# Attention steps of two score tiles, four shift matmuls at once, row scores in two pairs

## The chip, the cores and the metric

One Trainium2 chip, 8 cores. Each core runs the same program on its own sequence (one of the 8 batch rows). The metric is the device time of the slowest core, in microseconds, as the median of repeated runs.

## The reference

One pre-norm transformer layer: `x + attention(layernorm(x))`, then `x + ffn(layernorm(x))` with a shared expert and the two best of eight routed experts per token. The attention is what the change touches:

```python
b, s, d = x.shape                          # 8, 2048, 2048
q = (x @ wq + bq).reshape(b, s, 16, 128)   # 16 heads
k = (x @ wk + bk).reshape(b, s, 2, 128)    # 2 key/value groups
v = (x @ wv + bv).reshape(b, s, 2, 128)
...                                        # rotary embedding, q * 128 ** -0.5
scores = einsum('bqhd,bkhd->bhqk', q, k_exp) * 128 ** -0.5
attn = softmax(scores, axis=-1)
out = einsum('bhqk,bkhd->bqhd', attn, v_exp).reshape(b, s, d)
return out @ wo + bo
```

## The kernel before

Attention runs in 64 units: one head and 512 queries each, against 2048 keys. TensorE computes the scores twice. The row scores (queries on the partitions, 16 matmuls of 512 keys per unit, issued two units ahead into two PSUM banks, pb4 and pb5, in turn) are read by VectorE, which takes the maximum of each row; the key scores (keys on the partitions) go to the two PSUM tiles pp0 and pp1 of two banks each, get the negative row maximum added by shift matmuls of 32 contraction rows (the maximum is a bf16 value and its remainder, in two of the 32 rows), and are turned into exponentials by ScalarE. A row score n waits until the maximum of row score n-2 has been taken, since it overwrites its bank. The values matmuls (16 for each of four query tiles of 128) use the exponentials of the unit before. A unit is eight steps; in each, TensorE issues in this order two key scores, two shift matmuls, two row scores, and half of a query tile's values (eight matmuls).

Of the kernel before, what the change touches and what calls it, by code (L numbers as in the profile page):

```python
# [8 lines left out]
BF16 = mybir.dt.bfloat16  # L9
I32 = mybir.dt.int32  # L10
AF = mybir.ActivationFunctionType
ALU = mybir.AluOpType
# [4 lines left out]
H = 16  # L17
G = 2
# [9 lines left out]
NKQ = 2 * 4 + H * 4  # L28
UNITS = 64
# [110 lines left out]
def ge(eng, sem, value):  # L140
    if value > 0:
        eng.wait_ge(sem, value)
# [417 lines left out]
def vector_program(nc, R, S):  # L560
# [36 lines left out]
    for m in range(8, NKQ):  # L597
        if m >= ride:
            for n in range(2 * (m - ride), 2 * (m - ride + 1)):
                row_max(ve, R, S, n)  # L600
        if m == ride + 8:
            for part in range(3):
                shift_cols(ve, own, R, S, 0, part)
        rope(ve, own, R, S, m)
# [4 lines left out]
    for u in range(UNITS + 2):  # L609
        for st in range(8):  # L610
            if u + 2 < UNITS:
                for n in range(16 * (u + 2) + 2 * st, 16 * (u + 2) + 2 * st + 2):
                    row_max(ve, R, S, n)
            if 1 <= st < 4 and u + 1 < UNITS:
                shift_cols(ve, own, R, S, u + 1, st - 1)
            if u >= 2 and st == 0:
                ve.wait_ge(S.a_raw, 4 * (u - 1))
                ge(ve, S.q_nm, u - 3)
                ve.reciprocal(R.rsum[u % 2][:], R.raw[u % 2][:].rearrange("p (j d) -> p j d", d=VW)[:, :, HD]  # L619
                              ).then_inc(S.v_rc, 1)  # L620
# [103 lines left out]
def shift_cols(ve, own, R, S, u, part):  # L724

    cols = R.mt[u % 2][:].rearrange("p (j r w) -> p j r w", j=4, r=4)
    nm = R.nm[:].unsqueeze(2).broadcast_to([128, 4, 2])
    if part == 0:
        ve.wait_ge(S.v_max, 16 * (u + 1))
        ge(ve, S.v_mt, u)  # L730
        own.mark(ve.tensor_reduce(R.nm[:], R.mx[u % 2][:].rearrange("p (j b) -> p j b", b=4), AX.X, ALU.max,
                                  negate=True))
    elif part == 1:
        own.wait()
        ge(ve, S.p_mt, u - 1)
        own.mark(ve.tensor_copy(cols[:, :, 0:2, 0], nm))
    else:
        own.wait()
        ve.tensor_tensor(cols[:, :, 0:2, 1], nm, cols[:, :, 0:2, 0], ALU.subtract).then_inc(S.v_mt, 1)


def rope(ve, own, R, S, m):
# [345 lines left out]
def tensor_program(nc, R, S):  # L1088
    te = nc.tensor
    te.wait_ge(S.v_const, 1)  # L1090
    te.wait_ge(S.id_ld, 16)
    for t in range(NT + 4):
        if t < NT:
            te.wait_ge(S.q_xn, t + 1)
            for half in range(2):
                ge(te, S.a_t, 2 * (t - 2) + half + 1)
                for i in range(8):
                    dc = half * 8 + i
                    mm = te.transpose(R.pb[4 + (2 * t + half) % 4][:].bitcast(BF16)[:, i * 128:(i + 1) * 128],
                                      R.xnb[t % 2][:, dc * 128:(dc + 1) * 128], R.idb[:])  # L1100
                mm.then_inc(S.p_t, 1)
        c, part = divmod(t - 4, 4)
# [6 lines left out]
        else:  # L1109
            te.wait_ge(S.wv_ld, 16)  # L1110
            for j in range(2 * part - 4, 2 * part - 2):
                g = 6 * c + 2 + j
                proj_free(te, S, g)
                tok = (4 * c + j) * 128
                for dc in range(DC):
                    mm = te.matmul(R.pb[g % 4][:, 0:G * HD], R.xnt[:, dc * T + tok:dc * T + tok + 128],  # L1116
                                   R.wv[:, dc * G * HD:(dc + 1) * G * HD], start=(dc == 0), stop=(dc == DC - 1))
# [12 lines left out]

    te.wait_ge(S.v_v, 16)
    turn_shift(te, R, S, 0)
    for u in range(UNITS + 2):
        if u == UNITS:
            te.wait_ge(S.a_ao, UNITS - 3)
            te.wait_ge(S.wo_ld, 16)
        g = u // 4 // (H // G)
        for st in range(8):
            if u < UNITS:
                if u == 0 and st < 2:  # L1140
                    te.wait_ge(S.a_ev, NKQ - 2 + 2 * st)
                if st == 0:
                    te.wait_ge(S.a_sh, u + 1)
                ge(te, S.a_e, 8 * u + st - 1)
                for i in range(2):
                    kc = 2 * st + i
                    te.matmul(R.pp[st % 2][:, i * 512:(i + 1) * 512],  # L1147
                              R.kt[g][:, kc * 128:(kc + 1) * 128],
                              R.q[:, u * 512:(u + 1) * 512], start=True, stop=False)
                for i in range(2):  # L1150
                    mm = te.matmul(R.pp[st % 2][:, i * 512:(i + 1) * 512], R.onesb[32 * i:32 * i + 32, :],  # L1151
                                   R.sh[u % 2][32 * i:32 * i + 32, :], start=False, stop=True)
                mm.then_inc(S.p_s, 1)
            if u + 2 < UNITS:
                if st == 0:
                    te.wait_ge(S.v_out, 8 + 4 * ((u + 2) // 4 + 1))
                for n in range(16 * (u + 2) + 2 * st, 16 * (u + 2) + 2 * st + 2):
                    score_rows(te, R, S, n)
            if 1 <= u <= UNITS:
                values(te, R, S, u - 1, st)  # L1160
            if u == UNITS and st in (1, 3, 5) or u == UNITS + 1 and st == 0:
                out_proj(te, R, S, 0, st // 2 if u == UNITS else 3)
            if st == 4 and u + 1 < UNITS:
                turn_shift(te, R, S, u + 1)
            if st == 6 and u >= 2:
                te.wait_ge(S.q_nm, u - 1)
                te.wait_ge(S.a_sh, min(u + 2, UNITS))
                for i in range(4):
                    mm = te.transpose(R.pb[7][:, :].bitcast(BF16)[:, 512 + i * 128:640 + i * 128],
                                      R.aon[u % 2][:, i * 128:(i + 1) * 128], R.idb[:])  # L1170
                mm.then_inc(S.p_ao, 1)

    te.wait_ge(S.rc_ld, 32)
    te.wait_ge(S.gw_ld, 16)
    for t in range(NT):
# [7 lines left out]
        if t > 0:  # L1183
            te.wait_ge(S.v_xn2, t)
            for half in range(2):
                ge(te, S.a_turn, 2 * (t - 2) + half + 1)
                for c in range(8):
                    dc = half * 8 + c
                    mm = te.transpose(R.pb[4 + half][:].bitcast(BF16)[:, c * 128:(c + 1) * 128],
                                      R.xn2n[(t - 1) % 2][:, dc * 128:(dc + 1) * 128], R.idb[:])  # L1190
                mm.then_inc(S.p_turn, 1)

    k = 0
    for i, (kind, first, tiles, _) in enumerate(BLOCKS):
# [12 lines left out]
        for oc in range(HC):  # L1207
# [6 lines left out]
            if i == 0:  # L1214
# [8 lines left out]
                if oc == 5:  # L1223
# [3 lines left out]
                              start=True, stop=True).then_inc(S.p_cnt, 1)  # L1227
        te.wait_ge(S.w3_ld, 16 * (min(i, FIRST_SHARED) + 1))
        for oc in range(HC):
            up(te, R, S, J.w3[i][oc], R.w3b, xt, oc, width, HID, xs)  # L1230
            if i == 0 and oc == 7:
                te.wait_ge(S.v_oh, 1)
                for c in range(2 * NT):
                    mm = te.matmul(R.pb[7][:, 256:256 + 4 * NTILE], R.ohp[:, c * 128:(c + 1) * 128],
                                   R.ohn[:, c * 4 * NTILE:(c + 1) * 4 * NTILE], start=(c == 0),
                                   stop=(c == 2 * NT - 1))
# [7 lines left out]
        for j in range(tiles):  # L1244
            for n in range(4):
                job = J.w2[i][j][n]
                bank_free(te, S, job)
                for hc in range(HC):
                    if j == 0 and n == 0:
                        emptied(te, S, J.w3[i][hc])  # L1250
                    mm = te.matmul(R.pb[job % RING][:, 0:512],  # L1251
                                   R.h[:, hc * 512 + j * 128:hc * 512 + (j + 1) * 128],
                                   R.w2b[:, hc * D + n * 512:hc * D + (n + 1) * 512],
                                   start=(hc == 0), stop=(hc == HC - 1))
# [8 lines left out]
def out_proj(te, R, S, t, n):  # L1263

    ge(te, S.v_res, 4 * (t - 1) + n + 1)
    for dc in range(DC):
        col = dc * T + t * 128
        mm = te.matmul(R.pb[n][:, 0:512], R.q[:, col:col + 128],  # L1268
                       R.wobf[:, dc * D + n * 512:dc * D + (n + 1) * 512],
                       start=(dc == 0), stop=(dc == DC - 1))  # L1270
    mm.then_inc(S.p_wo, 1)


def score_rows(te, R, S, n):

    u, i = divmod(n, 16)
    qt, kb = divmod(i, 4)
    g = u // 4 // (H // G)
    ge(te, S.v_max, n - 1)
    te.matmul(R.pb[4 + n % 2][:, 0:512], R.q[:, u * 512 + qt * 128:u * 512 + (qt + 1) * 128],  # L1280
              R.kt[g][:, kb * 512:(kb + 1) * 512], start=True, stop=True).then_inc(S.p_max, 1)


def turn_shift(te, R, S, u):

    te.wait_ge(S.v_mt, u + 1)
    ge(te, S.a_ao, u - 3)
    ge(te, S.a_sh, u)
    for j in range(4):
        mm = te.transpose(R.pb[7][:, :].bitcast(BF16)[:, j * 128:(j + 1) * 128],  # L1290
                          R.mt[u % 2][:, j * 128:(j + 1) * 128], R.idb[:])
    mm.then_inc(S.p_mt, 1)


def values(te, R, S, u, st):

    qt, half = divmod(st, 2)
    a = 4 * u + qt
    g = u // 4 // (H // G)
    if half == 0:  # L1300
        ge(te, S.a_raw, a)
        te.wait_ge(S.a_e, 8 * u + 8)
    for kc in range(8 * half, 8 * half + 8):
        mm = te.matmul(R.pb[6][:, 0:VW],  # L1304
                       R.et[u % 2][:, kc * 512 + qt * 128:kc * 512 + (qt + 1) * 128],
                       R.vtm[:, g, kc, :], start=(kc == 0), stop=(kc == 15))
    if half == 1:
        mm.then_inc(S.p_av, 1)


# [64 lines left out]
def build_program():  # L1375
    nc = bass.Bass("TRN2", target_bir_lowering=False)
    with ExitStack() as top:
        R, S = declare(nc, top)
        sync_program(nc, R, S)
        gpsimd_program(nc, R, S)  # L1380
        vector_program(nc, R, S)
        scalar_program(nc, R, S)
        tensor_program(nc, R, S)
    return nc
# [85 lines left out]
```

## Time and profile before

| | before |
|---|---|
| time, median of 3 runs | 2894.48 us (2892.7 to 3181.13) |
| profiled execution: its time, and its span on the slowest core | 2888.11 us, 2887.1 us |
| TensorE busy (share of the span) | 2776.9 us (96%) |
| VectorE busy | 1356.3 us (47%) |
| ScalarE busy | 1038.3 us (36%) |
| mean granted TensorE clock, 8 cores | 0.986 to 0.992 |
| row maxima (VectorE, L720) | 1024, mean 686 ns |
| exponentials (ScalarE, L985) | 512, mean 1023 ns |
| key scores L1147, shift matmuls L1151, row scores L1280 (TensorE) | 1024 each; busy 307.5, 200.2 and 314.2 us |
| values L1304 (TensorE) | 4096, busy 326.9 us |

One row of a table is one group of instructions of one source line. Matmuls are pipelined, so the durations of single ones overlap, and the pace of TensorE is read from start to start in the timeline.

### The profile page before, as it was taken

How to read it: one execution, taken by the hardware profiler on the slowest of the kernel's cores; microseconds unless marked ns; L12 is line 12 of the kernel's file. 1: busy time of each engine (PE TensorE's matmuls, PEld its weight loads, DVE VectorE, ACT ScalarE, POOL GpSimd, SP SyncE). 2: the span in 40 equal slices, each digit the busy share in tenths (PEclk: the TensorE clock that was granted, in tenths of full speed). 3: DMA queues.
4: the chain of work that ended last, by engine and by line, in shares of the span. 5: the costliest groups of instructions: out<-in, count | busy, mean ns of one | idle time of the engine just before them, and what ended most of it. 6: DMA issues, size and time to landing. Idle time of an engine off the chain costs nothing.

```text
span 2887.1 us, 52280 instructions; the slowest of 8 cores (2868.5 to 2887.1 us)
## 1 busy us (share of the span) xinstructions
PE 2776.9 (96%) x19122; PEld 1526.4 (53%) x19122; DVE 1356.3 (47%) x2325; ACT 1038.3 (36%) x1550; POOL 337.2 (12%) x294
## 2 busy tenths in 40 slices
PE   4999999999999999999998998999999899999999
PEld 3644455555555555544444445555464555646776
DVE  4655877677777777754444611212121121212555
ACT  3555566666666666661112011111111111111000
POOL 3200000000000000012231100001000010101211
PEclk8999999999999999999999999999999999999999
DMA  9999999986546546443568959677795978758996
GB/s 265 153 117 120 119 148 110 111 100 111 91 86 118 110 96 118 80 97 140 189 201 268 322 196 323 244 290 249 253 314 225 314 253 286 261 222 293 329 316 241
DMA packets 77524, 569.01 MB, mean 197 GB/s; under 512 B 32592, under 2 KB 32864, under 8 KB 45152
## 3 DMA queue, kind: packets, MB, share of 16 engines
q0 software_dynamic: 31920, 420.81, 62.0%
q1 hardware_dynamic: 45360, 144.85, 14.0%
q8 instruction: 165, 2.70, 0.4%
q14 instruction: 79, 0.65, 0.1%
HBM read 600.37 MB, written 210.76 MB: 281 GB/s over the span
## 4 chain that ended last, share of the span: by engine, by line
PE 88%; DMA 5%; DVE 2%; issue 2%; ACT 1%; POOL 0%; DVEq 0%; ACTq 0%; POOLq 0%; SPq 0%
PE pp L1347 18%; PE pb L1280 10%; PE pp L1251 9%; PE pb L1347 9%; PE pb L1304 8%; PE pp L1328 8%; PE pp L1147 8%; PE pp L1268 6%; PE pp L1151 6%; PE pb L1251 4%; DMA w1b<-s_w,widx 3%; DMA xin<-x 2%; PE pp L1116 1%; DMA w1b<-s_w 1%; PE pp L1358 1%
## 5 line engine op out<-in xcount | busy, mean ns | idle before, releaser
L720 DVE TENSOR_REDUCE mx<-pb 128x1 f32<-128x512 f32 x1024 | 659.4, 686 | 259.2 <-PE pb L1280 258.5
L985 ACT ACTIVATE et<-pp 128x1024 bf16<-128x1024 f32 x512 | 524.0, 1023 | 313.7 <-PE pp L1151 302.3
L1304 PE MATMUL pb<-kv,et 128*128 128x129 bf16 x4096 | 326.9, 222 | 9.7 <-ACT raw L981 4.7
L1304 PEld LDWEIGHTS pb<-kv,et 128*128 128x128 bf16 x4096 | 274.1, 98 | 97.2 <-issue 23.0
L1280 PE MATMUL pb<-kv,q 128*128 128x512 bf16 x1024 | 314.2, 387 | 3.2 <-DVE mx L720 2.8
L1147 PE MATMUL pp<-q,kv 128*128 128x512 bf16 x1024 | 307.5, 382 | 6.6 <-issue 4.2
L1251 PE MATMUL pp<-w2b,h 128*128 128x512 bf16 x1312 | 294.6, 382 | 3.5 <-DMA w2b<-s_w,widx 2.0
L1347 PE MATMUL pp<-xtb,w3b 128*128 128x256 bf16 (+2 forms) x1920 | 282.6, 308 | 2.7 <-issue 2.7
L1347 PE MATMUL pp<-xtb,w1b 128*128 128x512 bf16 (+2 forms) x1760 | 270.8, 315 | 12.1 <-DMA w1b<-s_w,widx 10.8
L1328 PE MATMUL pp<-xnt,wsl 128*128 128x512 bf16 x1152 | 253.0, 380 | 0.7 <-DMA wsl<-wkp 0.7
L1347 PEld LDWEIGHTS pp<-xtb,w3b 128*128 128x128 bf16 x1920 | 178.2, 98 | 101.1 <-issue 2.8
L1268 PE MATMUL pp<-wobf,q 128*128 128x512 bf16 x1024 | 226.4, 379 | 0.0
L1347 PEld LDWEIGHTS pp<-xtb,w1b 128*128 128x128 bf16 x1760 | 162.8, 99 | 115.9 <-issue 19.0
L697 DVE TENSOR_TENSOR h<-h,pp 128x256 bf16<-128x256 bf16 (+2 forms) x120 | 60.4, 505 | 339.7 <-PE pp L1347 339.5
L1251 PEld LDWEIGHTS pp<-w2b,h 128*128 128x128 bf16 x1312 | 128.6, 98 | 157.4 <-issue 11.5
L1151 PE MATMUL pp<-sh,onesb 32*128 32x512 bf16 x1024 | 200.2, 388 | 0.0
L1328 PEld LDWEIGHTS pp<-xnt,wsl 128*128 128x128 bf16 x1152 | 112.4, 98 | 135.6 <-issue 2.0
L467 POOL TENSOR_TENSOR aon<-raw,rsum 128x512 bf16<-128x512 f32 x64 | 66.5, 1039 | 885.2 <-DVE rsum L619 885.2
L1151 PEld LDWEIGHTS pp<-sh,onesb 32*128 32x128 bf16 x1024 | 48.2, 91 | 221.9 <-issue 221.9
L1280 PEld LDWEIGHTS pb<-kv,q 128*128 128x128 bf16 x1024 | 87.5, 96 | 139.4 <-issue 119.7
L1347 PE MATMUL pb<-xtb,w1b 128*128 128x256 bf16 (+2 forms) x1008 | 150.3, 309 | 11.3 <-DMA w1b<-s_w 5.8
L1268 PEld LDWEIGHTS pp<-wobf,q 128*128 128x128 bf16 x1024 | 98.2, 98 | 113.1
(226 smaller groups left out, 2419.9 us busy)
## 6 DMA issues: line engine op xcount, KB each, us to landing
s_out<-base SPq DMA_DIRECT2D x43, 1024.0 KB, 10.3
s_w<-w1p POOLq DMA_DIRECT2D x9, 4096.0 KB, 32.2
s_w<-w3p POOLq DMA_DIRECT2D x9, 4096.0 KB, 31.3
s_w<-w2p POOLq DMA_DIRECT2D x9, 4096.0 KB, 29.3
xin<-x SPq DMA_DIRECT2D x16, 1024.0 KB, 27.9
xres<-x SPq DMA_DIRECT2D x16, 1024.0 KB, 7.9
s_xmid<-xres SPq DMA_DIRECT2D x16, 1024.0 KB, 3.8
y<-base SPq DMA_DIRECT2D x16, 1024.0 KB, 10.8
```

What stands on the lines that cost most here:

```text
L467: gp.tensor_tensor(R.aon[w % 2][:].rearrange("p (j d) -> p j d", d=HD), R.raw[w % 2][:].rearrange("p (j d) -> p j d", d=VW)[:, :, 0:HD], R ...
L697: ve.tensor_mul(hs, hs, R.pb[J.w3[i][oc] % RING][:, 0:width]).then_inc(S.v_ring, 1)
L720: ve.tensor_reduce(R.mx[n // 16 % 2][:, n % 16:n % 16 + 1], R.pb[4 + n % 2][:, 0:512], AX.X, ALU.max).then_inc(S.v_max, 1)
L985: sc.activation(R.et[u % 2][:, st * 1024:(st + 1) * 1024], R.pp[st % 2][:, :], AF.Exp, scale=1.0 / HD).then_inc(S.a_e, 1)
L1147: te.matmul(R.pp[st % 2][:, i * 512:(i + 1) * 512], R.kt[g][:, kc * 128:(kc + 1) * 128], R.q[:, u * 512:(u + 1) * 512], start=True, stop=F ...
L1151: mm = te.matmul(R.pp[st % 2][:, i * 512:(i + 1) * 512], R.onesb[32 * i:32 * i + 32, :], R.sh[u % 2][32 * i:32 * i + 32, :], start=False, ...
L1251: mm = te.matmul(R.pb[job % RING][:, 0:512], R.h[:, hc * 512 + j * 128:hc * 512 + (j + 1) * 128], R.w2b[:, hc * D + n * 512:hc * D + (n + ...
L1268: mm = te.matmul(R.pb[n][:, 0:512], R.q[:, col:col + 128], R.wobf[:, dc * D + n * 512:dc * D + (n + 1) * 512], start=(dc == 0), stop=(dc = ...
L1280: te.matmul(R.pb[4 + n % 2][:, 0:512], R.q[:, u * 512 + qt * 128:u * 512 + (qt + 1) * 128], R.kt[g][:, kb * 512:(kb + 1) * 512], start=Tru ...
L1304: mm = te.matmul(R.pb[6][:, 0:VW], R.et[u % 2][:, kc * 512 + qt * 128:kc * 512 + (qt + 1) * 128], R.vtm[:, g, kc, :], start=(kc == 0), sto ...
L1328: mm = te.matmul(R.pb[g % 4][:, 0:CT], w[:, dc * 128:(dc + 1) * 128], R.xnt[:, dc * T + c * CT:dc * T + (c + 1) * CT], start=(dc == 0), st ...
L1347: mm = te.matmul(R.pb[job % RING][:, 0:width], w[:, dc * stride + oc * 128:dc * stride + (oc + 1) * 128], xt[:, dc * xs:dc * xs + width], ...
```

## The change

A step now handles two score tiles, a into pp0 and b into pp1; a unit is four steps. In a step TensorE issues: key scores a (2), shift a (2) and shift b (2) next to one another, on four different groups of 32 contraction rows, then key scores b (2), which accumulate onto the shift; then row scores (2), half of a query tile's values (8), row scores (2), the other half (8). Both step sizes issue the same count of matmuls per unit. The shift columns are written four times instead of twice (VectorE's copy and subtraction go from 128x8 to 128x16). The first values of a unit wait for four of the eight exponentials, the rest for all. The turn of the shift comes after key scores b of step 2, that of the normed output in step 3, ahead of the row scores. The last two passes (no scores left) stand in a loop of their own.

```diff
@@ -724,7 +724,7 @@
 def shift_cols(ve, own, R, S, u, part):
 
     cols = R.mt[u % 2][:].rearrange("p (j r w) -> p j r w", j=4, r=4)
-    nm = R.nm[:].unsqueeze(2).broadcast_to([128, 4, 2])
+    nm = R.nm[:].unsqueeze(2).broadcast_to([128, 4, 4])
     if part == 0:
         ve.wait_ge(S.v_max, 16 * (u + 1))
         ge(ve, S.v_mt, u)
@@ -733,10 +733,10 @@
     elif part == 1:
         own.wait()
         ge(ve, S.p_mt, u - 1)
-        own.mark(ve.tensor_copy(cols[:, :, 0:2, 0], nm))
+        own.mark(ve.tensor_copy(cols[:, :, :, 0], nm))
     else:
         own.wait()
-        ve.tensor_tensor(cols[:, :, 0:2, 1], nm, cols[:, :, 0:2, 0], ALU.subtract).then_inc(S.v_mt, 1)
+        ve.tensor_tensor(cols[:, :, :, 1], nm, cols[:, :, :, 0], ALU.subtract).then_inc(S.v_mt, 1)
 
 
 def rope(ve, own, R, S, m):
@@ -1130,45 +1130,47 @@
 
     te.wait_ge(S.v_v, 16)
     turn_shift(te, R, S, 0)
-    for u in range(UNITS + 2):
+    for u in range(UNITS):
+        g = u // 4 // (H // G)
+        for k in range(4):
+            a, b = 2 * k, 2 * k + 1
+            if u == 0 and k == 0:
+                te.wait_ge(S.a_ev, NKQ - 2)
+            if k == 0:
+                te.wait_ge(S.a_sh, u + 1)
+            ge(te, S.a_e, 8 * u + a - 1)
+            key_scores(te, R, u, g, a, start=True, stop=False)
+            add_shift(te, R, u, a, start=False, stop=True).then_inc(S.p_s, 1)
+            if u == 0 and k == 0:
+                te.wait_ge(S.a_ev, NKQ)
+            ge(te, S.a_e, 8 * u + b - 1)
+            add_shift(te, R, u, b, start=True, stop=False)
+            key_scores(te, R, u, g, b, start=False, stop=True).then_inc(S.p_s, 1)
+            if k == 2 and u + 1 < UNITS:
+                turn_shift(te, R, S, u + 1)
+            if k == 3 and u >= 2:
+                turn_normed(te, R, S, u)
+            if k == 0 and u + 2 < UNITS:
+                te.wait_ge(S.v_out, 8 + 4 * ((u + 2) // 4 + 1))
+            for half in range(2):
+                if u + 2 < UNITS:
+                    for i in range(2 * half, 2 * half + 2):
+                        score_rows(te, R, S, 16 * (u + 2) + 4 * k + i)
+                if u > 0:
+                    for i in range(2 * half, 2 * half + 2):
+                        values(te, R, S, u - 1, k, i)
+    for u in range(UNITS, UNITS + 2):
         if u == UNITS:
             te.wait_ge(S.a_ao, UNITS - 3)
             te.wait_ge(S.wo_ld, 16)
-        g = u // 4 // (H // G)
-        for st in range(8):
-            if u < UNITS:
-                if u == 0 and st < 2:
-                    te.wait_ge(S.a_ev, NKQ - 2 + 2 * st)
-                if st == 0:
-                    te.wait_ge(S.a_sh, u + 1)
-                ge(te, S.a_e, 8 * u + st - 1)
-                for i in range(2):
-                    kc = 2 * st + i
-                    te.matmul(R.pp[st % 2][:, i * 512:(i + 1) * 512],
-                              R.kt[g][:, kc * 128:(kc + 1) * 128],
-                              R.q[:, u * 512:(u + 1) * 512], start=True, stop=False)
-                for i in range(2):
-                    mm = te.matmul(R.pp[st % 2][:, i * 512:(i + 1) * 512], R.onesb[32 * i:32 * i + 32, :],
-                                   R.sh[u % 2][32 * i:32 * i + 32, :], start=False, stop=True)
-                mm.then_inc(S.p_s, 1)
-            if u + 2 < UNITS:
-                if st == 0:
-                    te.wait_ge(S.v_out, 8 + 4 * ((u + 2) // 4 + 1))
-                for n in range(16 * (u + 2) + 2 * st, 16 * (u + 2) + 2 * st + 2):
-                    score_rows(te, R, S, n)
-            if 1 <= u <= UNITS:
-                values(te, R, S, u - 1, st)
-            if u == UNITS and st in (1, 3, 5) or u == UNITS + 1 and st == 0:
-                out_proj(te, R, S, 0, st // 2 if u == UNITS else 3)
-            if st == 4 and u + 1 < UNITS:
-                turn_shift(te, R, S, u + 1)
-            if st == 6 and u >= 2:
-                te.wait_ge(S.q_nm, u - 1)
-                te.wait_ge(S.a_sh, min(u + 2, UNITS))
+        for k in range(4):
+            if u == UNITS:
                 for i in range(4):
-                    mm = te.transpose(R.pb[7][:, :].bitcast(BF16)[:, 512 + i * 128:640 + i * 128],
-                                      R.aon[u % 2][:, i * 128:(i + 1) * 128], R.idb[:])
-                mm.then_inc(S.p_ao, 1)
+                    values(te, R, S, u - 1, k, i)
+            if u == UNITS and k < 3 or u == UNITS + 1 and k == 0:
+                out_proj(te, R, S, 0, k if u == UNITS else 3)
+            if k == 3:
+                turn_normed(te, R, S, u)
 
     te.wait_ge(S.rc_ld, 32)
     te.wait_ge(S.gw_ld, 16)
@@ -1292,19 +1294,47 @@
     mm.then_inc(S.p_mt, 1)
 
 
-def values(te, R, S, u, st):
-
-    qt, half = divmod(st, 2)
+def key_scores(te, R, u, g, st, start, stop):
+
+    for i in range(2):
+        kc = 2 * st + i
+        mm = te.matmul(R.pp[st % 2][:, i * 512:(i + 1) * 512], R.kt[g][:, kc * 128:(kc + 1) * 128],
+                       R.q[:, u * 512:(u + 1) * 512], start=start, stop=stop)
+    return mm
+
+
+def add_shift(te, R, u, st, start, stop):
+
+    for i in range(2):
+        r = 32 * (2 * (st % 2) + i)
+        mm = te.matmul(R.pp[st % 2][:, i * 512:(i + 1) * 512], R.onesb[r:r + 32, :],
+                       R.sh[u % 2][r:r + 32, :], start=start, stop=stop)
+    return mm
+
+
+def turn_normed(te, R, S, u):
+
+    te.wait_ge(S.q_nm, u - 1)
+    te.wait_ge(S.a_sh, min(u + 2, UNITS))
+    for i in range(4):
+        mm = te.transpose(R.pb[7][:, :].bitcast(BF16)[:, 512 + i * 128:640 + i * 128],
+                          R.aon[u % 2][:, i * 128:(i + 1) * 128], R.idb[:])
+    mm.then_inc(S.p_ao, 1)
+
+
+def values(te, R, S, u, qt, part):
+
     a = 4 * u + qt
     g = u // 4 // (H // G)
-    if half == 0:
+    if part == 0:
         ge(te, S.a_raw, a)
-        te.wait_ge(S.a_e, 8 * u + 8)
-    for kc in range(8 * half, 8 * half + 8):
+    if part % 2 == 0:
+        te.wait_ge(S.a_e, 8 * u + (4 if qt == 0 and part == 0 else 8))
+    for kc in range(4 * part, 4 * part + 4):
         mm = te.matmul(R.pb[6][:, 0:VW],
                        R.et[u % 2][:, kc * 512 + qt * 128:kc * 512 + (qt + 1) * 128],
                        R.vtm[:, g, kc, :], start=(kc == 0), stop=(kc == 15))
-    if half == 1:
+    if part == 3:
         mm.then_inc(S.p_av, 1)
```

## Rows read from the trace of the kernel before

**Rows 1.** Timeline inside attention: start, duration (us), engine, line, operation, [idle before].
```profile
906.65 0.59 PE L1147 MATMUL pp<-q,kv 128*128 128x512 bf16 x2
...
907.18 0.39 PE L1151 MATMUL pp<-sh,onesb 32*128 32x512 bf16 x2
...
907.50 0.61 PE L1280 MATMUL pb<-kv,q 128*128 128x512 bf16 x2
...
907.95 0.64 PE L1304 MATMUL pb<-kv,et 128*128 128x129 bf16 x8
908.00 1.29 DVE L720 TENSOR_REDUCE mx<-pb 128x1 f32<-128x512 f32 x2 [0.47 <-PE pb L1280]
...
908.42 0.59 PE L1147 MATMUL pp<-q,kv 128*128 128x512 bf16 x2
```

**Rows 2.** Busy time by stretch (us, instructions), with TensorE's granted clock.
```profile
800.00:1000.00 200.00, 197.76 (x1628) 105.14 (x1625) 144.52 (x272) 135.06 (x190) 17.07 (x19) 1.00 0.53 100
```

## The prediction

> In attention TensorE bounds the kernel: in a 200 us stretch it is busy for 197.76 us, VectorE for 144.52 and ScalarE for 135.06 [rows 2]. A step takes 1.77 us from start to start: 0.53 for the key scores, 0.32 for the shift pair, 0.45 for the row scores and 0.47 for half a tile's values [rows 1].
>
> Two old steps take 3.54 us. The new step drops one shift stint (0.32 us), if four shift matmuls overlap as two do now, and one of the two switches into it (key scores 0.53 against 0.45 for the same columns), so its own work is 3.14 us. Over 256 steps that alone would save about 102 us.
>
> But the row scores now come in pairs 0.92 us apart (0.45 plus 0.47) where they were 1.77 us apart, and there are only two banks. VectorE begins on a pair 0.50 us after the pair's start and needs 1.29 us for both maxima [rows 1]. So the fourth row score, which would start 1.14 us after the first, must wait for the second maximum, which ends at 1.79; with about 0.04 us to release it, it starts at 1.83. From there 0.22 for it, 0.47 of values, and 0.53, 0.32 and 0.45 follow: 3.82 us a step. TensorE loses about 0.68 us to waiting and gains 0.40. VectorE and ScalarE keep slack in the sum, so the alternation binds, not their throughput. For the 248 steps with row scores that is 0.28 us each, +69 us, less 3 us in the last two units, where no row scores are left.
>
> The strongest way to the other side: the fourth row score waits only about 0.2 us, because the maxima start or release earlier than these rows say; then a step takes 3.34 us and the kernel about 2,845 us.
>
> I predict 2,960 us, with a range of 2,925 to 2,990 us; the chances are 0.08 for faster by over 2%, 0.34 for within 2%, and 0.58 for slower by over 2%.

## The result, and the profile after

The change made the kernel slower.

| | before | after |
|---|---|---|
| median of the runs | 2894.48 us | 3007.5 us |
| ratio after / before, 95% interval | | 1.03 [1.017, 1.043] |
| profiled execution: its time, and its span on the slowest core | 2888.11, 2887.1 us | 2964.59, 2963.3 us |
| spans of the eight cores | 2868.5 to 2887.1 us | 2945.1 to 2963.3 us |
| mean granted TensorE clock, 8 cores | 0.986 to 0.992 | 0.987 to 0.992 |
| TensorE busy | 2776.9 us (96%) | 2742.1 us (93%) |
| shift matmuls, TensorE busy | 200.2 us | 102.5 us |
| maxima (VectorE): count, mean | 1024, 686 ns | 1024, 686 ns |

The median after is that of five runs, two of which had one die at a lower clock; the ratio leaves such runs out on both sides, and it puts the changed kernel at about 1.03 x 2894.48 = 2,981 us.

The difference lies in attention. Busy time by stretch, before and then after, each from the first key scores of unit 0 to the last shift; the columns are the stretch (us), its length, busy time and instructions of TensorE's matmuls, its weight loads, VectorE, ScalarE and GpSimd, granted clock, DMA share, GB/s:

```profile
351.10:1300.00 948.90, 932.66 (x7564) 490.99 (x7564) 667.04 (x1247) 633.88 (x886) 80.57 (x86) 0.99 0.68 106
```

```profile
348.40:1368.30 1019.90, 895.52 (x7550) 483.46 (x7550) 662.65 (x1247) 620.12 (x885) 80.60 (x86) 0.99 0.78 98
```

The stretch grew by 71.0 us, of the 76.2 us by which the span grew. TensorE is busy for 37 us less in it, at the same clock, and idle for 124 us where it was idle for 16. What it waits for, from the waits of TensorE in the same stretch after (line, releaser: us in total, times, longest):

```profile
PE pb L1282 <- DVE mx L720: 122.3, 491, 1.7
PE pp L1301 <- ACT sh L1037: 2.3, 1, 2.3
PE pb L1292 <- DVE mt L739: 1.9, 1, 1.9
PE pb L1282 <- issue: 0.2, 1, 0.2
```

All but 4.4 us is one kind of wait: a row score (L1282) for a maximum (L720), 491 times. That is two waits in nearly each of the 248 steps with row scores. Before, the same wait came to 2.8 us in all:

```profile
PE pb L1280 <- DVE mx L720: 2.8, 5, 1.8
```

Now one step in the timeline of the changed kernel (start, duration, engine and line), which answers to [rows 1]:

```profile
908.04 0.59 PE L1301 MATMUL pp<-q,kv 128*128 128x512 bf16 x2
...
908.57 0.39 PE L1310 MATMUL pp<-sh,onesb 32*128 32x512 bf16 x4
...
908.89 0.60 PE L1301 MATMUL pp<-q,kv 128*128 128x512 bf16 x2
...
909.34 0.39 PE L1320 MATMUL pb<-idb,aon 128*128 128x128 bf16 x4
...
909.56 0.59 PE L1282 MATMUL pb<-kv,q 128*128 128x512 bf16 x2
...
909.99 0.63 PE L1334 MATMUL pb<-kv,et 128*128 128x129 bf16 x8
910.04 2.61 DVE L720 TENSOR_REDUCE mx<-pb 128x1 f32<-128x512 f32 x4 [1.52 <-PE pb L1282]
...
910.88 0.38 PE L1282 MATMUL pb<-kv,q 128*128 128x512 bf16 x1 [0.26 <-DVE mx L720]
...
911.48 0.38 PE L1282 MATMUL pb<-kv,q 128*128 128x512 bf16 x1 [0.22 <-DVE mx L720]
...
911.70 0.64 PE L1334 MATMUL pb<-kv,et 128*128 128x129 bf16 x8
...
912.17 0.59 PE L1301 MATMUL pp<-q,kv 128*128 128x512 bf16 x2
```

Read it from start to start. The four shift matmuls take 0.32 us (908.57 to 908.89), as two did before. The step is 4.13 us long, 0.22 of which are the transposes that one step in two holds; so the step itself takes 3.91 us, where two old steps took 3.53 (906.65 to 910.18 in the trace before). The row scores start at 909.56 and, with nothing in the way, the third would follow the values at about 910.46 and the fourth at 910.68. They start at 910.88 and 911.48: the fourth row score is 1.92 us behind the first. TensorE is thus 0.80 us late by the end of the row scores. The trace marks only 0.26 and 0.22 us of this as idle, because a matmul's recorded duration (0.38 us) is longer than the 0.22 us in which the next could follow it; the 122.3 us of waits are a lower bound of the delay.

The Trainium skill, "Perfetto Trace Analysis", section "Identifying Performance Opportunities", says that a gap which repeats on the engine that should be saturated can mean too few SBUF or PSUM buffers for the next tile. The trace agrees: the same wait 491 times, each on one of two banks. No run gave the row scores a third bank; the experiments change their spacing and the length of the maxima.

### The profile page after: what moved, and what is told of

It is laid out like the page before. It is cut to its first block, busy times and chain, and to the rows that moved or that the text cites. A ratio compares the mean times of both kernels' runs of the same rounds, so it can differ in the third digit from the quotient of the medians.

```text
span 2963.3 us, 52536 instructions; the slowest of 8 cores (2945.1 to 2963.3 us)
## 1 busy us (share of the span) xinstructions
PE 2742.1 (93%) x19122; PEld 1520.0 (51%) x19122; DVE 1348.9 (46%) x2325; ACT 1025.9 (35%) x1550; POOL 340.5 (11%) x294
## 4 chain that ended last, share of the span: by engine, by line
PE 75%; DVE 9%; issue 7%; DMA 7%; ACT 1%; DVEq 0%; POOL 0%; ACTq 0%; POOLq 0%; SPq 0%
PE pp L1377 17%; PE pp L1253 9%; PE pp L1301 8%; PE pb L1377 8%; PE pp L1358 8%; DVE mx L720 7%; PE pp L1270 6%; PE pb L1282 5%; PE pb L1334 4%; PE pb L1253 4%; PE pp L1310 3%; DMA w1b<-s_w,widx 3%; DMA xin<-x 2%; DMA w1b<-s_w 1%; PE pp L1116 1%
## 5 line engine op out<-in xcount | busy, mean ns | idle before, releaser
L720 DVE TENSOR_REDUCE mx<-pb 128x1 f32<-128x512 f32 x1024 | 660.1, 686 | 341.1 <-PE pb L1282 335.9
L985 ACT ACTIVATE et<-pp 128x1024 bf16<-128x1024 f32 x512 | 496.3, 1021 | 132.9 <-PE pp L1310 132.7
L1282 PE MATMUL pb<-kv,q 128*128 128x512 bf16 x1024 | 345.3, 380 | 122.5 <-DVE mx L720 122.3
L1334 PEld LDWEIGHTS pb<-kv,et 128*128 128x128 bf16 x4096 | 280.1, 98 | 80.8 <-issue 7.9
L1282 PEld LDWEIGHTS pb<-kv,q 128*128 128x128 bf16 x1024 | 94.1, 97 | 265.4 <-issue 232.4
L981 ACT COPY raw<-pb 128x129 f32<-128x129 f32 x256 | 68.6, 268 | 283.0 <-PE pb L1334 283.0
L1377 PE MATMUL pb<-xtb,w3b 128*128 128x512 bf16 (+2 forms) x896 | 141.3, 317 | 3.3 <-issue 3.3
```

The source lines that it names most:

```text
L720: ve.tensor_reduce(R.mx[n // 16 % 2][:, n % 16:n % 16 + 1], R.pb[4 + n % 2][:, 0:512], AX.X, ALU.max).then_inc(S.v_max, 1)
L981: sc.copy(R.raw[a // 4 % 2][:, a % 4 * VW:(a % 4 + 1) * VW], R.pb[6][:, 0:VW]).then_inc(S.a_raw, 1)
L985: sc.activation(R.et[u % 2][:, st * 1024:(st + 1) * 1024], R.pp[st % 2][:, :], AF.Exp, scale=1.0 / HD).then_inc(S.a_e, 1)
L1334: mm = te.matmul(R.pb[6][:, 0:VW], R.et[u % 2][:, kc * 512 + qt * 128:kc * 512 + (qt + 1) * 128], R.vtm[:, g, kc, :], start=(kc == 0), sto ...
L1377: mm = te.matmul(R.pb[job % RING][:, 0:width], w[:, dc * stride + oc * 128:dc * stride + (oc + 1) * 128], xt[:, dc * xs:dc * xs + width], ...
```

## The experiments

Theory A: with two banks, the regrouped row scores come too soon after one another and wait for VectorE. Theory B: the two-tile step or the four shifts at once are slower in themselves. Theory C: VectorE has too much to do.

**Only TensorE's order changed: row scores spread over the step.**

```diff
             add_shift(te, R, u, b, start=True, stop=False)
+            if k == 0 and u + 2 < UNITS:
+                te.wait_ge(S.v_out, 8 + 4 * ((u + 2) // 4 + 1))
+            rows = u + 2 < UNITS
+            first = 16 * (u + 2) + 4 * k
+            if rows:
+                score_rows(te, R, S, first)
             key_scores(te, R, u, g, b, start=False, stop=True).then_inc(S.p_s, 1)
...
-            if k == 0 and u + 2 < UNITS:
-                te.wait_ge(S.v_out, 8 + 4 * ((u + 2) // 4 + 1))
+            if rows:
+                score_rows(te, R, S, first + 1)
             for half in range(2):
-                if u + 2 < UNITS:
-                    for i in range(2 * half, 2 * half + 2):
-                        score_rows(te, R, S, 16 * (u + 2) + 4 * k + i)
                 if u > 0:
                     for i in range(2 * half, 2 * half + 2):
                         values(te, R, S, u - 1, k, i)
+                if rows:
+                    score_rows(te, R, S, first + 2 + half)
```

> The changed kernel with the same instructions and only TensorE's order inside a step altered: key scores a, four shifts, row score, key scores b, row score, half of the values, row score, the other half, row score. Theory A (two banks: the third and fourth row score of a step come too soon after the first and second and wait for VectorE's maxima): in the changed kernel a row score could start 1.33 us after the one two before it; here two of them lie about 1.36 us apart by the row, so the waits go, a step falls from 3.90 to about 3.15 us, and the kernel to about 2,780 us (2,760 to 2,820). Theory B (the two-tile step itself is slower: four shifts at once, accumulating onto the shift, ScalarE fed later): the same matmuls stay, so about 2,960 us. Theory C (VectorE has too much to do, with the wider shift columns): its work is the same, so about 2,960 us.

Measured: ratio to before 0.9841 [0.9792, 0.989]; profiled execution 2841.65 us, cores 2796.9 to 2840.3 us. One step in its timeline, with the transposes again:

```profile
905.39 0.59 PE L1306 MATMUL pp<-q,kv 128*128 128x512 bf16 x2
...
905.92 0.40 PE L1315 MATMUL pp<-sh,onesb 32*128 32x512 bf16 x4
...
906.25 0.39 PE L1287 MATMUL pb<-kv,q 128*128 128x512 bf16 x1
...
906.48 0.59 PE L1306 MATMUL pp<-q,kv 128*128 128x512 bf16 x2
...
907.13 0.38 PE L1287 MATMUL pb<-kv,q 128*128 128x512 bf16 x1
...
907.82 0.38 PE L1287 MATMUL pb<-kv,q 128*128 128x512 bf16 x1
...
908.51 0.38 PE L1287 MATMUL pb<-kv,q 128*128 128x512 bf16 x1
...
908.72 0.59 PE L1306 MATMUL pp<-q,kv 128*128 128x512 bf16 x2
```

and the waits of TensorE from 352 to 1240 us (line, releaser: us in total, times, longest):

```profile
PE pb L1339 <- issue: 23.6, 15, 4.0
PE pp L1315 <- issue: 15.4, 7, 3.6
PE pb L1287 <- issue: 14.0, 7, 2.7
PE pp L1306 <- issue: 7.1, 20, 1.9
PE pb L1287 <- DVE mx L720: 5.2, 11, 2.7
```

The same matmuls in another order: no row score of this step waits, and 3.33 us less 0.22 for the transposes is 3.11 us a step. The wait for maxima falls to 5.2 us, from 109.8 us in the same stretch of the changed kernel (the trace lacks 108 of this run's 1024 row-score records, so a few waits may be missing). B and C both said that nothing would change, and both fall. The time stayed above the 2,760 to 2,820 us expected by A. The trace shows where: an undisturbed unit (four steps) took 12.87 us, but the mean of the 60 units from the second on is 14.32, 87 us more in all. 56 us of that are gaps of 0.5 us and more in which TensorE waited for nothing that the profile shows ("issue"); the last section comes back to them.

**Half of each maximum left out** (256 of 512 scores are read), in the changed kernel:

```diff
-    ve.tensor_reduce(R.mx[n // 16 % 2][:, n % 16:n % 16 + 1], R.pb[4 + n % 2][:, 0:512], AX.X,
+    ve.tensor_reduce(R.mx[n // 16 % 2][:, n % 16:n % 16 + 1], R.pb[4 + n % 2][:, 0:256], AX.X,
...
```

> The changed kernel, but VectorE takes each maximum over 256 of the 512 row scores, so half of the maximum's work is left out; TensorE's work and order are those of the changed kernel. Theory A: a pair of maxima falls from 1.29 to about 0.76 us, the fourth row score starts about 1.39 us after the first instead of 1.92, a step falls by about 0.53 us to 3.37, and the kernel to about 2,835 us (2,810 to 2,860). Theory B: about 2,960 us. Theory C: faster as well, so this run does not tell A from C.

Measured: ratio to before 0.9875 [0.9841, 0.991]; profiled execution 2856.69 us. Its timeline, one step:

```profile
909.00 0.59 PE L1301 MATMUL pp<-q,kv 128*128 128x512 bf16 x2
...
910.52 0.59 PE L1282 MATMUL pb<-kv,q 128*128 128x512 bf16 x2
...
911.00 0.76 DVE L720 TENSOR_REDUCE mx<-pb 128x1 f32<-128x256 f32 x2 [1.71 <-PE pb L1282]
911.58 0.71 PE L1282 MATMUL pb<-kv,q 128*128 128x512 bf16 x2
...
912.60 0.59 PE L1301 MATMUL pp<-q,kv 128*128 128x512 bf16 x2
```

A pair of maxima takes 0.76 us instead of 1.29, and the third row score starts 1.06 us after the first instead of 1.32; 3.60 us less 0.22 is 3.38 us a step. TensorE's own work is untouched and 108 us are gone (2964.59 - 2856.69), so B falls here too: the step is as long as VectorE's maxima make it.

**The same half left out of the kernel before**, as a control.

> The kernel before, with each maximum taken over 256 of the 512 row scores (half of the maximum's work is left out), as a control. Theory A: in the kernel before the pairs are 1.77 us apart and hardly a row score waits for a maximum (2.8 us in all), so about 2,890 us, within half a per cent. Theory C, if VectorE's work already limited the kernel before: faster by some per cent.

Measured: ratio 0.9965 [0.9951, 0.9979], about 10 us. The same cut that gives the changed kernel 108 us gives the old one 10, and not the some per cent of theory C: there, the maxima had room.

**The four shifts at once undone**, the rest of the change kept:

```diff
-            add_shift(te, R, u, b, start=True, stop=False)
-            key_scores(te, R, u, g, b, start=False, stop=True).then_inc(S.p_s, 1)
+            key_scores(te, R, u, g, b, start=True, stop=False)
+            add_shift(te, R, u, b, start=False, stop=True).then_inc(S.p_s, 1)
```

> The changed kernel with the four shifts at once undone: key scores a, shift a, key scores b, shift b, then the order of the changed kernel (two row scores, half of the values, two row scores, the other half). Theory A: the waits of the row scores stay, and what the merged shift saves is lost, about 0.40 us a step: 4.30 us, and the kernel about 3,065 us (3,040 to 3,090). Theory B with the merged shift as the culprit: about 2,890 us or less. Theory C: about 2,960 us, since VectorE does the same and has the longer step to do it in.

Measured: profiled execution 3068.03 us. Its timeline, one step without transposes:

```profile
905.63 0.59 PE L1301 MATMUL pp<-q,kv 128*128 128x512 bf16 x2
...
906.15 0.39 PE L1310 MATMUL pp<-sh,onesb 32*128 32x512 bf16 x2
...
906.48 0.61 PE L1301 MATMUL pp<-q,kv 128*128 128x512 bf16 x2
...
907.01 0.39 PE L1310 MATMUL pp<-sh,onesb 32*128 32x512 bf16 x2
907.34 0.60 PE L1282 MATMUL pb<-kv,q 128*128 128x512 bf16 x2
...
908.67 0.38 PE L1282 MATMUL pb<-kv,q 128*128 128x512 bf16 x1 [0.26 <-DVE mx L720]
...
909.27 0.38 PE L1282 MATMUL pb<-kv,q 128*128 128x512 bf16 x1 [0.22 <-DVE mx L720]
...
909.96 0.59 PE L1301 MATMUL pp<-q,kv 128*128 128x512 bf16 x2
```

The step is 4.33 us, 0.42 longer than with four shifts at once, and the kernel 103 us slower than the changed one. The waits are the same (1.33 and 1.93 us after the first row score). So the two halves of the change can be told apart: the new order of row scores and values, with the small rest of the change (wider shift columns, moved turns), costs 3068.03 - 2888.11 = 180 us, and the merged shift gives 103 of them back. In a step the order alone accounts for it: 4.33 us less the old 3.53 is 0.80, the delay of the row scores.

## Why the prediction was right

The kernel became slower because the row scores (the matmuls whose row maxima VectorE takes, four in a step, 16 in a unit of four steps) were moved closer together than their two PSUM banks and VectorE's maxima allow. The trace shows the wait of a row score for a maximum 491 times, 122.3 us recorded, and a step 0.80 us longer for it. With only the order changed, the four row scores spread over the step, the wait fell from 109.8 to 5.2 us in the same stretch, and the kernel took 2841.65 us, faster than before (2888.11) instead of slower (2964.59). With half of each maximum left out and the order of the change kept it took 2856.69 us; the same half left out of the kernel before was worth about 10 us.

The prediction was 2,960 us, slower by over 2%, for this reason; the profiled execution took 2964.59 us, and the interval of the ratio, [1.017, 1.043], lies wholly on the slow side, though it reaches below 2%. The 2,981 us that the ratio of 1.03 gives lie inside the range of 2,925 to 2,990; the median of all five runs, 3007.5 us, lies above it.

- *TensorE's own work falls from 3.54 us in two old steps to 3.14 in a new one, because four shift matmuls overlap as two did and one switch into them goes.* Right. Four took 0.32 us, as two had; the key scores that no shift follows took 0.45 us where those ahead of a shift took 0.53; and with the waits gone a step took 3.11 us. With the shifts two and two again, in the order of the change, the step was 0.42 us longer and the kernel 103 us slower; the forecast was 0.40 and 102. The Trainium skill, "TensorEngine Tiling (Array Packing)", section "Tiling Modes", says that changing the tiling mode drains TensorE; the trace agrees in that key scores ahead of the 32-row matmuls cost 0.08 us more than others.
- *The fourth row score waits for the second maximum.* Right, and a little short: it was to start 1.83 us after the first and started at 1.92. VectorE began 0.48 us after the pair's start and took 1.29 us for the first two maxima, as read before the change; the release to TensorE was put at 0.04 us, with no row behind it, and showed as about 0.14 in the step and in the chain of waits. The third row score waited too (1.32 us where 0.90 was possible), which the sum contained without naming it, since the fourth's wait covers it.
- *A step takes 3.82 us, +0.28, and 248 steps +69 us.* The mechanism was right and the size too small: the step took 3.91 us, +0.38 on the old 3.53, and the usual unit of 16.06 us (four steps and two groups of transposes) was 1.51 us longer than the old one of 14.55. Over the 62 units with row scores that is 94 us, but the stretch of attention grew by 71.0 only. Read from the start of each unit's first key score, the difference lies in three places. Over the 60 units from the second on, the kernel before had lost some 17 us above its usual unit and the changed kernel lost some 3; the waits that the trace records, other than those for maxima, fell from 15.3 to 4.4 us, and in the kernel before one unit took 19.90 us, with a gap of 2.3 us and a granted clock of 0.50 from 533.4 to 540.1 us. The first and the last unit with row scores grew by 0.7 us together instead of 3.0. And the last two units, without row scores, shortened by 6.8 us up to the last shift, where the forecast had 3. So the total was close in part by luck: the step was forecast some 25 us too short over the kernel, and some 20 us that were not in the sum nearly cancel that.
- *VectorE and ScalarE keep slack.* Right: in the stretch of attention after the change VectorE is busy for 662.65 of 1019.90 us and ScalarE for 620.12, and the order with spread row scores ran the same work of both in a shorter stretch (906.8 us from the first key scores to the last shift).
- *The way to the other side, maxima that start or release earlier, at about 2,845 us.* It did not happen: VectorE started 0.02 us earlier than read before and released later. Halving the maxima, which no part of the change does, produced about the step forecast for it (3.38 against 3.34 us) and a time of 2856.69 us.

## What to carry to other kernels

A producer with two buffers may be issued again only after its consumer's latency (start, work and release: here 1.32 us from a row score's start to the next one in its bank, and 1.70 for the second of a pair, whose maximum is taken after the first's), so look at the spacing of the producer's issues, not at the busy shares: VectorE was 65% busy and still held TensorE up twice a step. When two steps are merged to save a switch, keep the shared buffers' issues as far apart as they were; here the merge was worth 103 us and the spacing cost 180. Moving the four row scores of a step kept the merge and took the waits away: 3.11 us a step instead of 3.91, though the whole kernel gained less than that, for the reason told below. Judge such a wait from start to start: the idle time in the trace (0.48 us) was little more than half of the delay (0.80).

## What the runs showed of the hardware

When the waits for maxima went, another limit came up. In the kernel with spread row scores TensorE stood still 28 times for 0.5 to 4.0 us between 352 and 1240 us, 56 us together, waiting for nothing that the profile shows; the kernel before had six such gaps of 8 us together, the changed kernel none. They come some 14 us apart or roughly a multiple of it (882.91, 896.95, 911.92 us). Ahead of each of the 28 a packet of the DMA queue of instructions started 2.2 to 3.1 us before TensorE went on, and 2.2 to 3.3 us ahead of the six gaps of the kernel before and of 16 such gaps in the changed kernel with halved maxima. That queue had 67 packets in the 888 us, so by chance one in some 14 gaps would have such a packet ahead of it. This is the packet ahead of the gap that ended at 911.92 us, from the DMA view of 909.42 to 909.92 us (packets, MB, share of 16 engines):

```profile
q0 software_dynamic: 2, 0.07, 112.6%
q8 instruction: 1, 0.02, 10.9%
```

That points to TensorE running ahead of the loading of its own code, and would explain why the two kernels that wait for maxima throughout (the changed one, and the one with the shifts two and two) show none of it; no run here changed the loading, so it is argued and not shown.

The longest gap, 3.98 us, ended at 515.27 us, and the granted clock fell behind it. Busy time by stretch in the same kernel (the three last figures are the granted clock, the DMA share and GB/s):

```profile
505.00:511.00 6.00, 5.84 (x58) 3.50 (x57) 5.00 (x9) 4.58 (x7) 0.00 (x0) 1.00 1.00 111
511.00:515.20 4.20, 0.29 (x5) 0.17 (x3) 0.79 (x2) 0.68 (x2) 0.00 (x0) 1.00 0.90 105
...
515.90:519.30 3.40, 3.40 (x17) 1.36 (x16) 1.74 (x3) 1.88 (x3) 0.00 (x0) 0.50 1.20 135
...
521.00:525.00 4.00, 3.95 (x35) 2.19 (x33) 3.43 (x9) 2.70 (x4) 0.00 (x0) 1.00 1.04 115
```

TensorE did nearly nothing for 4.2 us and was then granted 0.50 of full speed, the level of 1.2 GHz, from 515.90 to 519.30 us; from 521 on it had 1.00, the level of 2.4 GHz. Over 352 to 1240 us this core's mean is 0.97, against 1.00 for the changed kernel. So a gap can cost more than its own length: the units lost 87 us where the gaps make 56. The lower clock is part of the rest: the trace has it at 0.50 for 44 us of the stretch, which costs some 22 us, as an estimate.
